# Graph attention on one core: GpSimd multiplies four and two tiles of alternate blocks, maxima split without TensorE, output projection moved ahead of the maxima

## What was changed

- Even blocks: GpSimd multiplies all four tiles in one instruction. Odd blocks: GpSimd multiplies two, VectorE two (one in each block's time). TensorE forms five score tiles in an even block's turn and three in an odd one's, and the V product waits for the new counts.
- The output projection stands ahead of the maxima unit in TensorE's and VectorE's order; the adjacency transpose of VectorE stands behind it.
- The maxima are no longer transposed on TensorE: ScalarE makes the high halves, VectorE the low ones and a 32x32 block transpose, and four DMAs place them.
- The mean and variance come from `bn_aggr` on VectorE, one per tile, instead of seven small instructions per chunk; GpSimd takes over a small add and a multiplication by -1.
- x + bias is added on GpSimd in the projection stage, stored to HBM (512 KB per chunk) and read back in the attention, where x was read before and GpSimd added the bias.

```diff
+def on_vector(i, x):
+    return i % 2 == 1 and x >= 2
 def block_items(i, first, last):
-    return (tiles[:2] + max_t + [("max",)] + tiles[2:3] + extra_items(j, u, first, last) + tiles[3:] + [("pvd",)])
+    extra = extra_items(j, u, first, last)
+    if i % 2 == 0:
+        return (score_items(i + LB, (0, 1), last) + extra + [("max",)] + score_items(i + LB, (2, 3), last)
+                + score_items(i + LB + 1, (2,), last) + [("pvd",)])
+    return extra + [("max",)] + score_items(i + LB, (1, 0, 3), last) + [("pvd",)]
...
 # SyncE, projection stage, each chunk
+                    sp.wait_ge(xb_done, n + 1)
+                    sp.dma_start(xb_rows[chunk_rows(n), :].rearrange("(t p) d -> p t d", p=P), xb_st[:, s]
+                                 ).then_inc(xb_stored[s], 16)
...
 # TensorE, V product
-                                    pe.wait_ge(mul_b, LEAD + 2 * V + 1)
-                                if x == 2:
-                                    pe.wait_ge(mul_b, LEAD + 2 * V + 2)
-                                    pe.wait_ge(mul_a, LEAD + V + 1)
+                                    pe.wait_ge(mul_b, LEAD + V + 1)
+                                if x == 2 and i % 2 == 1:
+                                    pe.wait_ge(mul_a, LEAD + NBLK * b + i + 1)
...
 # ScalarE, at block 11
+                nc.scalar.activation(mparts[:, 0, :], m16[:, :, 0], ACT.Copy, scale=-1.0).then_inc(mhi, 1)
+                act.wait_ge(mhi, J + 1)
+                nc.scalar.activation(m16[:, :, 1], mparts[:, 0, :], ACT.Copy).then_inc(mhi_back, 1)
...
 # VectorE, end of block 11
+                    nc.vector.tensor_reduce(mparts[:, 1, :], m16[:, :, :], AX_X, ALU.add, negate=True).then_inc(mlo, 1)
+                nc.vector.transpose(mrow[:, :], mparts[:, :, :].rearrange("p r n -> p (r n)")).then_inc(maxt_cp, 1)
...
 # VectorE, each block
-                    kt = adj_turn(j, u, last)
-                    if kt:
-                        turn_adj(b, *kt)
-                    if unit:
-                        max_out(b, *unit, mx_ps)
-                    if not (last and i + LB >= NBLK):
-                        weights_a(b, i + LB, ps[:, banks[("s", i + LB, 3)], :])
-                    for item in extra_items(j, u, first, last):
-                        ring_out(item, ps[:, banks[item], :], b)
+                    for item in extra:
+                        ring_out(item, ps[:, banks[item], :], b)
+                    if unit:
+                        max_out(b, *unit, mx_ps)
+                    if kt:
+                        turn_adj(b, *kt)
+                    a, x = (i + LB + 1, 2) if i % 2 == 0 else (i + LB, 3)
+                    if not (last and a >= NBLK):
+                        weights_a(b, a, x, ps[:, banks[("s", a, x)], :])
+                    for item in extra:
+                        aggregate(b, *item[1:])
+                    if has_max_t(j, u, last):
+                        turn_maxima(b, j + 1)
...
 # GpSimd, weights
-                pool.wait_ge(exp_b, 3 * V + 2)
-                nc.gpsimd.tensor_tensor(slot[:, 0:2], slot[:, 0:2], ...
-                pool.wait_ge(exp_b, 3 * V + 3)
-                nc.gpsimd.tensor_tensor(slot[:, 2], slot[:, 2], adjT[:, c % 2, 2 * w + 1, :], ALU.mult
+                if i % 2 == 0:
+                    pool.wait_ge(exp_b, 6 * half + 4)
+                    both = slot.rearrange("p (k h) q -> p k h q", k=2)
+                    nc.gpsimd.tensor_tensor(both, both, adjT[:, c % 2, 2 * w:2 * w + 2, :].unsqueeze(2)
+                                            .to_broadcast([P, 2, 2, QC]), ALU.mult).then_inc(mul_b, 1)
+                else:
+                    pool.wait_ge(exp_b, 6 * half + 6)
+                    nc.gpsimd.tensor_tensor(slot[:, 0:2], slot[:, 0:2],
+                                            adjT[:, c % 2, 2 * w, :].unsqueeze(1).to_broadcast([P, 2, QC]), ALU.mult
+                                            ).then_inc(mul_b, 1)
```

More of the change, by code:

```diff
@@ L65, in block_of, with exp_place @@
     return j, s, w
+def on_vector(i, x):
+    return i % 2 == 1 and x >= 2
+def exp_place(i, x):
+    return 6 - x if i % 2 else x + 1
 def max_unit(j, u, last):
@@ L105, in has_max_t, with score_items @@
     return u == MAX_AT and not (last and j == NPASS - 1)
+def score_items(i, order, last):
+    return [] if last and i >= NBLK else [("s", i, x) for x in order]
 def block_items(i, first, last):
     j, u = divmod(i, 2 * NW)
-    tiles = [] if last and i + LB >= NBLK else [("s", i + LB, x) for x in range(4)]
-    max_t = [("max_t", j + 1)] if has_max_t(j, u, last) else []
-    return (tiles[:2] + max_t + [("max",)] + tiles[2:3] + extra_items(j, u, first, last) + tiles[3:] + [("pvd",)])
+    extra = extra_items(j, u, first, last)
[3 more added lines that the diff above has]
+    return extra + [("max",)] + score_items(i + LB, (1, 0, 3), last) + [("pvd",)]
 def tail_items():
@@ L120, in prologue_ring_items @@
 def prologue_ring_items():
-    return [("max_t", 0)] + [("s", i, x) for i in range(LB) for x in range(4)]
+    return score_items(0, (0, 1, 2, 3), False) + score_items(1, (2, 1, 0, 3), False)
 RING = 3
@@ L151, in ring_before @@
 def ring_before(first):
-    held = [("s", LB - 1, x) for x in range(4 - RING, 4)]
+    held = score_items(1, (1, 0, 3), False)
     if first:
@@ L179, in attention_layer @@
         minus_half = sb("minus_half", [P, QT], F32)
+        minus_one = sb("minus_one", [P, QT], F32)
+        ln_eps = sb("ln_eps", [P, QT], F32)
         adjT = sb("adjT", [P, 2, KT, QC], F32)
@@ L188, in attention_layer @@
         mpart = sb("mpart", [P, 2, 4, QT, N // 512], F32)
-        m16 = sb("m16", [P, 4 * QT], F32)
-        mrow = sb("mrow", [4 * QT, 2, P], F16)
+        m16 = sb("m16", [P, 4 * QT, 2], F32)
+        mparts = sb("mparts", [P, 2, 4 * QT], F16)
+        mrow = sb("mrow", [P, 32], F16)
         pvd_s = sb("pvd_s", [P, 2, QC], F32)
@@ L197, in attention_layer @@
         stats = sb("stats", [P, QT, 6], F32)
-        mv = sb("mv", [P, 7, QT], F32)
+        mv = sb("mv", [P, QT, 2], F32)
         rstd = sb("rstd", [P, QT], F32)
@@ L287, in consumed @@
                 i, x = k, item[2]
[L288 to L292, removed]
+                half = NBLK // 2 * b + i // 2
+                if on_vector(i, x):
+                    return mul_a, LEAD + 2 * half + x - 1
+                return exp_b, 6 * half + exp_place(i, x)
             return y_done, LEAD + (NC * b + k) * QT + item[2] + 1
@@ L297, in _ @@
         def _(sp):
-            for done in (*hi_stored, *lo_stored, *v_stored, out_done, *raw_in, *rscr_in, *rden_in):
+            for done in (*hi_stored, *lo_stored, *v_stored, *xb_stored, out_done, *raw_in, *rscr_in, *rden_in):
                 sp.sem_inc(done, LEAD)
@@ L350, in place_maxima @@
                 sp.wait_ge(maxt_cp, NPASS * b + j + 1)
-                for r in range(2):
-                    sp.dma_start(qst[KROWS + r:KROWS + r + 1, j % 2], mrow[:, r, :]
-                                 ).then_inc(mrow_in[j % 2], 16)
+                for i in range(4):
+                    sp.dma_start(qst[KROWS:SROWS, j % 2].rearrange("r h (t q) -> r (h t) q", t=QT)[:, :, i * 32:(i + 1) * 32],
+                                 mrow[i * 32:(i + 1) * 32, :]).then_inc(mrow_in[j % 2], 16)
             def store(b, c):
@@ L403, in _ @@
                 sp.wait_ge(v_stored[s], LEAD + 16 * B * NC // 2)
+                sp.wait_ge(xb_stored[s], LEAD + 16 * B * NC // 2)
             for piece in range(2, KT // 2 + 2):
@@ L505, in _ @@
         def _(pe):
-            for done in (v_ps, maxt_mm):
+            for done in (v_ps,):
                 pe.sem_inc(done, LEAD)
-            pe.wait_ge(const_ready, 2)
+            pe.wait_ge(const_ready, 4)
             pe.wait_ge(w_ready, 64)
@@ L701, in _ @@
                 act.wait_ge(v_stored[s], LEAD + 16 * B * NC // 2)
+                act.wait_ge(xb_stored[s], LEAD + 16 * B * NC // 2)
             def add_eps(b, cc, piece):
@@ L706, in add_eps, with split_maxima @@
                 nc.scalar.activation(part, part, ACT.Copy, bias=ADJ_EPS).then_inc(eps_done, 1)
+            def split_maxima(b, k):
+                J = NPASS * b + k
+                act.wait_ge(m_ready, J + 1)
+                if not isinstance(b, int) or b > 0 or k > 0:
+                    act.wait_ge(maxt_cp, J)
+                nc.scalar.activation(mparts[:, 0, :], m16[:, :, 0], ACT.Copy, scale=-1.0).then_inc(mhi, 1)
+                act.wait_ge(mhi, J + 1)
+                nc.scalar.activation(m16[:, :, 1], mparts[:, 0, :], ACT.Copy).then_inc(mhi_back, 1)
             def exponent(item, bank, b):
                 i, x = item[1], item[2]
-                V = NBLK * b + i
-                if x == 3:
-                    act.wait_ge(st_a, V + 1)
+                half = NBLK // 2 * b + i // 2
+                if on_vector(i, x):
+                    act.wait_ge(st_a, 2 * half + x - 1)
```

(73 more changed lines are left out.)

32 lines of the change are left out of this document (15 added, 17 removed).

## The computation

```python
q, k, v = (split_heads(x @ W.T) for W in (Wq, Wk, Wv))
scores = jnp.einsum('bhqd,bhkd->bhqk', q, k) / math.sqrt(32) + jnp.log(adj + 1e-06)[:, None]
out = jnp.einsum('bhqk,bhkd->bhqd', softmax(scores), v)
x = layernorm(x + out.reshape(b, n, 256) @ Wo.T + bo)
```

## The kernel as it stood

| | before |
|---|---|
| median of 3 runs | 4335.52 us (4331.62 to 4350.2) |
| the profiled execution, its span | 4346.71 us, 4344.9 us |
| mean granted TensorE clock | 0.975 |
| PE, DVE, ACT, POOL busy | 94%, 85%, 62%, 88% |
| busy from 250 to 4250 us: PE, DVE, ACT, POOL | 3807.78, 3520.09, 2572.72, 3763.32 us |
| chain that ended last | PE 54%, POOL 25%, issue 12%, DVE 5% |
| first 250 us: PE busy, POOL busy, DMA share | 238.92 us, 14.82 us, 0.73 |
| output projection L607, all 512 matmuls | 146.4 us busy on PE |

### One profiled run, no edit

One profiled execution on the slowest core, in us unless ns is written; L12 is line 12 of the kernel. 1 busy time (PEld: TensorE's weight loads), 2 busy tenths in 40 slices (PEclk: granted clock), 3 DMA queues, 4 the chain that ended last, 5 costly groups with the idle time before them and its releaser, 6 DMA issues.

```text
span 4344.9 us, 98318 instructions
## 1 busy us (share of the span) xinstructions
PE 4105.4 (94%) x31056; PEld 1351.9 (31%) x31056; DVE 3686.3 (85%) x3587; ACT 2704.9 (62%) x4805; POOL 3842.9 (88%) x2217
## 2 busy tenths in 40 slices
PE   8987999999999999999999999999999999999996
PEld 5642223222222232222232322222322322222322
DVE  5658898888888888888888898888988888889882
ACT  3324666666666666666666666666666666666664
POOL 1005999999999999999999999999999999999997
PEclk9987999999999999999999999999999999999998
DMA  6785333543345333443336333543346333453310
GB/s 212 239 244 88 62 66 75 102 81 66 60 90 101 70 66 75 93 91 59 63 82 115 67 66 71 98 90 57 60 86 109 72 61 69 99 86 66 61 42 24
DMA packets 1442777, 378.57 MB, mean 87 GB/s; under 512 B 1275216, under 2 KB 1415632, under 8 KB 1442256
## 3 DMA queue, kind: packets, MB, share of 16 engines
q1 hardware_dynamic: 1442256, 372.09, 41.6%
HBM read 286.39 MB, written 67.63 MB: 81 GB/s over the span
## 4 chain that ended last, share of the span: by engine, by line
PE 54%; POOL 25%; issue 12%; DVE 5%; ACT 2%; SPq 1%; DMA 1%; POOLq 0%; ACTq 0%; DVEq 0%
PE ps L654 22%; POOL pw L934 15%; PE ps L591 13%; PE ps L575 10%; POOL pw L938 8%; PE ps L533 5%; DVE mpart L819 3%; PE ps L607 3%; ACT pw L718 1%; POOL attnT L946 1%; DVE adjT L813 1%; DVE pw L804 1%; PE ps L524 1%; ACT ps L713 1%; SPq L346 0%
## 5 line engine op out<-in xcount | busy, mean ns | idle before, releaser
L934 POOL TENSOR_TENSOR pw<-pw,adjT 128x1024 f32<-128x1024 f32 x1024 | 2436.4, 2379 | 427.9 <-ACT pw L718 426.5
L819 DVE TENSOR_REDUCE mpart<-ps 128x4 f32<-128x2048 f32 x1024 | 2341.8, 2287 | 342.1 <-PE ps L575 338.0
L718 ACT ACTIVATE pw<-ps 128x512 f32<-128x512 f32 x3072 | 1711.3, 596 | 1260.8 <-PE ps L591 1253.9
L654 PE MATMUL ps<-pw,vmain 128*33 128x512 f32 x8192 | 1981.0, 602 | 29.9 <-POOL pw L934 23.4
L938 POOL TENSOR_TENSOR pw<-pw,adjT 128x512 f32<-128x512 f32 x1024 | 1322.8, 1292 | 45.5 <-ACT pw L718 45.5
L591 PE MATMUL ps<-qst,kmain 98*64 98x512 f16 x8192 | 1298.1, 391 | 36.0 <-issue 19.4
L575 PE MATMUL ps<-knat,qnat 32*128 32x512 f16 x12288 | 868.3, 386 | 115.5 <-DVE mpart L819 113.9
L591 PEld LDWEIGHTS ps<-qst,kmain 98*64 98x64 f16 x8192 | 398.0, 109 | 1209.6 <-issue 760.6
L804 DVE TENSOR_TENSOR pw<-ps,adjT 128x512 f32<-128x512 f32 x1024 | 698.7, 682 | 68.3 <-ACT ps L713 54.6
L654 PEld LDWEIGHTS ps<-pw,vmain 128*33 128x33 f32 x8192 | 456.6, 112 | 928.4 <-issue 446.0
L713 ACT ACTIVATE ps<-ps 128x512 f32<-128x512 f32 x1024 | 606.8, 593 | 98.2 <-PE ps L591 98.2
(11 more groups left out here) (39 smaller groups left out, 713.3 us busy)
## 6 DMA issues: line engine op xcount, KB each, us to landing
adj_nat<-in_adj SPq DMA_DIRECT2D x2048, 64.0 KB, 2.4
qk_parts<-adjT SPq DMA_DIRECT2D x128, 256.0 KB, 2.6
qst<-qk_parts SPq DMA_DIRECT2D x192, 128.0 KB, 2.9
kmain<-qk_parts SPq DMA_DIRECT2D x48, 512.0 KB, 9.1
adjT<-in_x SPq DMA_DIRECT2D x32, 512.0 KB, 4.4
v_rows<-adjT SPq DMA_DIRECT2D x32, 512.0 KB, 3.2
knat<-qk_parts SPq DMA_DIRECT2D x32, 512.0 KB, 3.7
qnat<-qk_parts SPq DMA_DIRECT2D x128, 128.0 KB, 2.7
```

The source lines that it names most:

```text
L654: mm = nc.tensor.matmul(pvd[h * 64:h * 64 + VW, :], vmain[:, g, 2 * w + x // 2, 2 * s + h, :], pw[:, i % RB, x, :], start=(w == 0 and x < ...
L718: nc.scalar.activation(pw[:, i % RB, x, :], bank, ACT.Exp, scale=SCALE).then_inc(exp_b, 1)
L819: nc.vector.tensor_reduce(mpart[:, k % 2, :, t, kc], banks, AX_X, ALU.max).then_inc(max_red, 1)
L934: nc.gpsimd.tensor_tensor(slot[:, 0:2], slot[:, 0:2], adjT[:, c % 2, 2 * w, :].unsqueeze(1).to_broadcast([P, 2, QC]), ALU.mult).then_inc(m ...
```

## On the chip

New time over old: 0.9706, so faster.

| | before | after |
|---|---|---|
| median | 4333.96 us | 4209.68 us (4208.13 to 4212.95) |
| ratio | | 0.9706, 95% interval 0.9686 to 0.9727 |
| profiled execution, its span | 4346.71, 4344.9 us | 4209.67, 4207.9 us |
| mean granted TensorE clock | 0.975 | 0.987 |
| PE, DVE, ACT, POOL busy | 94, 85, 62, 88% | 97, 85, 63, 88% |

A forecast was written before the change was run, and what follows sets the result against it. The prediction took TensorE, at 3.47 us an undisturbed block, as the bound, with its 230 us of waits the most to gain. Less unsized costs it expected about 195 us net: 4140 us, range 4065 to 4250.

The forecast's parts named there:

- The four-tile multiplication: GpSimd in the attention: about 4.56 us for four tiles, a pair of blocks 6.95 us instead of 7.40, 0.22 us a block.
- TensorE's 3.47 us a block as the floor: Attention blocks: undisturbed, TensorE runs back to back at 3.47 us a block, and its own work hardly changes.
- its waits as the most there is to gain: Attention: TensorE waits 0.23 us a block, some 230 us over 1024 blocks, the most the change can recover.
- Three reliefs: Attention: the change relieves TensorE's waits at the maxima transpose, behind the projection and for GpSimd, some 230 us together.
- GpSimd's load: Attention: TensorE waits for GpSimd, busy nearly all the time with 3.70 us of multiplications a block.
- the 1.7 us instructions of VectorE: Behind the output projection: VectorE's small instructions take up to 1.7 us each while TensorE waits; this goes.
- the transposed maxima: Block 11: TensorE must transpose the maxima and waits there, one block taking 7.86 us; this wait goes.
- The 7.86 us: Block 11, where TensorE transposes the maxima: the time the prediction gave for one block.
- the 300 expected: GpSimd: some 300 us freed by the four-tile multiplication and the moved bias add (77 us), more than TensorE can take up.
- 195 us expected net: Whole kernel: about 195 us saved, from at most 230 us of TensorE waits, after the costs named against it.
- The coarser hand-over: Attention, a cost: four exponentials must be done before a GpSimd multiplication starts; no size of its own.
- More stores in the projection stage: Projection stage, a cost: 16.8 MB more of stores where the DMA share is 0.73; no time given.

## Afterwards

### Why the prediction was right

**The main cause.** The forecast of 4140 us, 4065 to 4250, held the time, 4209.68 us, and the sign was right. What made the gain is work taken off GpSimd, the engine that was behind nearly all the time. With the bias add moved out of GpSimd's part of the attention, and nothing else changed there, the kernel took 4219.51 us against 4331.32, 112 us less, where the whole change saves 124. Before, GpSimd started a block's weights every 3.54 us (timeline of GpSimd before, 2136 to 2152 us) while TensorE needs 3.47:

```profile
2137.18 2.43 POOL L934 TENSOR_TENSOR pw<-pw,adjT 128x1024 f32<-128x1024 f32 x1
...
2140.72 2.43 POOL L934 TENSOR_TENSOR pw<-pw,adjT 128x1024 f32<-128x1024 f32 x1
...
2144.26 2.43 POOL L934 TENSOR_TENSOR pw<-pw,adjT 128x1024 f32<-128x1024 f32 x1
```

Four in five of all such steps were of that length. From its first multiplication of weights to its last GpSimd was busy for 3826 of 3946 us before and for 3746 of 3817 us with the bias add moved alone (worked out from the traces, as are its pauses below). So 80 us of work left, and 49 us of pauses left with it, 129 us between the profiled executions and 112 between the medians. The pauses that went lie behind the projection, where one delay had led to the next: VectorE's two-operand instruction waited for GpSimd (2.2 us in 25 of 32 chunks, then in one), TensorE waited for VectorE, and stretches at the lower clock followed TensorE's idle time (106 us, then 24). That is how the bias add gave back more than its own time. GpSimd did not catch up for good: it still started weights every 3.54 us, and at the worst block of a chunk it began them 4.2 us after the exponentials that they need, in the mean, instead of 5.2. TensorE's wait at the V product for GpSimd's last tile also fell, from 241 to 39 us, but it is no measure of the gain: with statistics, maxima path and bias changed together it was 300 us, and that kernel took 4204.36 us.

That the bias add had to go is not shown: the whole change with the bias add put back was not run. The four-tile multiplication also takes work off GpSimd, and in the whole change GpSimd has 187 us of pauses, more than the 77 us of the bias add, so the two may stand in for each other.

**TensorE's 3.47 us a block as the floor, and its waits as the most there is to gain: right.** Undisturbed pairs take 6.92 us after the change as before it. The waits were put at 230 us; by the chunks of the profiled execution, with 1.06 us for each of four projection tiles, they were (123.47 - 32 x 3.47 - 4 x 1.06) x 32, 262 us, of which 136 were recovered.

**Three reliefs, each counted as needed: the step that failed.** The prediction named GpSimd's load, the 1.7 us instructions of VectorE and the transposed maxima side by side. They largely overlap: the bias alone gives 112 us, the new grouping alone 73, the statistics alone 60, the maxima path alone 46, together 291, against 124 for all. Statistics, maxima path and bias together gave 136 us without the rest, so even these three add only 24 us to the bias. The 1.7 us of VectorE, a mean of 2.2 and 0.16, was a wait for GpSimd. The statistics and the maxima path took no work off GpSimd (3831 and 3823 us); what went with each is pauses of GpSimd, from 120 us to 49 and 63.

The 7.86 us that the prediction read as one block at the transposed maxima are two blocks, of 3.46 and 4.42 us. The chain of waits does not run through the unit between them, but TensorE's timeline before has it (2070 to 2079 us; L575 opens a unit, L601 is the transpose):

```profile
2070.42 0.82 PE L575 MATMUL ps<-knat,qnat 32*128 32x512 f16 x12
...
2073.88 0.83 PE L575 MATMUL ps<-knat,qnat 32*128 32x512 f16 x12
...
2078.08 0.27 PE L601 MATMUL ps<-ident,m 128*16 128x128 f32 x1 [0.67 <-DVE pw L804]
2078.30 0.83 PE L575 MATMUL ps<-knat,qnat 32*128 32x512 f16 x12
```

This is the transpose of a second pass, and there the relief was real: with the new maxima path alone that block fell from 4.39 to 3.46 us in the mean. In the first pass the block with the transpose took 4.87 us, and 4.54 with the new path alone; what else it waited for was not separated.

**The four-tile multiplication: its size right, its worth wrong.** It was put at 4.56 us and measured 4.54. But the records of GpSimd instructions that follow each other overlap by up to 0.1 us (2137.18 + 2.43 lies 0.11 us behind the start of the next instruction, at 2139.50), so durations added up, as in the prediction, overstate what fewer instructions free. From start to start a pair of blocks took 2 x 3.54 = 7.08 us before and 6.79 to 6.83 after (timeline of GpSimd after, 2055 to 2085 us):

```profile
2053.75 4.54 POOL L967 TENSOR_TENSOR pw<-pw,adjT 128x2048 f32<-128x2048 f32 x1
2058.26 2.35 POOL L971 TENSOR_TENSOR pw<-pw,adjT 128x1024 f32<-128x1024 f32 x1
2060.58 4.52 POOL L967 TENSOR_TENSOR pw<-pw,adjT 128x2048 f32<-128x2048 f32 x1
2065.07 2.34 POOL L971 TENSOR_TENSOR pw<-pw,adjT 128x1024 f32<-128x1024 f32 x1
2067.37 4.53 POOL L967 TENSOR_TENSOR pw<-pw,adjT 128x2048 f32<-128x2048 f32 x1
```

With the bias add, GpSimd's work fell by 208 us and not by the 300 expected. And beside the other parts the new grouping and the new orders together gave nothing: 4204.36 us without both, 4209.68 with both. The pauses of GpSimd rose from 48 to 187 us by them, from the first multiplication of weights to the last, while TensorE's idle time there stayed at 64. With the orders kept and only the grouping put back the kernel took 4308.86 us; with the grouping kept and only the orders put back, 4222.73.

**195 us expected net, 124 measured.** The coarser hand-over was named and given no size of its own. Cutting ScalarE's addition to the adjacency from 1.05 to 0.2 us in the changed kernel gave about 30 us back. The order of the projection was not named at all. Ahead of the maxima it makes blocks 12 to 15 take 19.49 us, against 18.24 with only the orders put back, as VectorE must finish a reduction and its weights before TensorE gets the bank for the next projection tile. In exchange block 16 takes 3.25 us and not 5.36, so the new orders are no net cost beside the new grouping. How the missing 71 us divide beyond the addition was not separated. That the time still fell inside the range is owed in part to the width of the range.

**More stores in the projection stage: right that they cost, and little.** The DMA share of the first 250 us rose from 0.73 to 0.89, and the unit of the first block came 4.3 us later.

### What to carry to other kernels

Where two engines run at nearly the same pace, look for the engine that is hardly ever idle, besides the one at the head of the chain: an instruction taken off it can be worth more than its own time, because its arrears turn up as waits on other engines, under other names. Waits that are read off side by side may share one cause, so before adding them up, ask which would still be there if that engine were on time. Parts of a change that are each worth something alone can be worth nothing together; leaving one out of the whole and putting one in alone answer different questions. Before a time is read between two rows of a chain of waits, look in the timeline for what the chain left out.

### What the runs showed of the hardware

A VectorE instruction of four elements a partition with two SBUF operands took 0.16 us when GpSimd was idle and 2.2 us when a GpSimd multiplication of 2.36 us had just begun. GpSimd's time for one, two and four tiles was 1.29, 2.38 and 4.54 us, so a doubling saves about 0.2 us by these durations. "GPSIMD Engine Reference" of the Trainium skill (section 3.1, "Elementwise — side-by-side cycle accounting") gives 4497 ns for an f32 `tensor_tensor` addition of 2048 elements, and the 4544 ns of the multiplication here, with one operand broadcast, agree.
